# Grouping batches by adapter in the split instead of in the move out of PSUM

## What was changed

Natural tiles go whole, as one copy, from PSUM to `u_raw`, in the order of the batches. The order of the adapters is made when `u_raw` is split: for every output tile ScalarE gathers four batches (four copies) into `u_hi`, and DVE subtracts batch by batch into `u_lo`. Where each batch lies is read from a new row `u_col`; the row of positions, with its matmul and its copy, is gone. Natural tile 3's blocks and the four low parts of the first weight move from DVE to GpSimd, tile 14's move out of PSUM from ScalarE to DVE, and one high part of the first weight comes one tile earlier. TensorE waits for the first weight's low parts one by one.

```diff
-U_COLS = ROWS + (SLOTS - 1) * CH
+U_COLS = ROWS + CH
...
-TO_DVE = (11, 13)
+TO_DVE = (11, 13, 14)
...
-BY_POOL = (0, 1, 4, 6, 9, 11, 13)
+BY_POOL = (0, 1, 3, 4, 6, 9, 11, 13)
 BY_DVE = (0,) + tuple(n for n in range(NAT) if n not in BY_POOL)
-POOL_FIRST = 7
-
-
-HI_AFTER = {9: 1, 10: 3, 12: 4}
+POOL_FIRST = 8
+
+
+HI_AFTER = {8: 1, 10: 3, 12: 4}
...
             pool.wait_ge(eye_added, CHUNKS)
             for n in BY_POOL[POOL_FIRST:]:
                 block(n)
+            for c in range(CHUNKS):
+                pool.wait_ge(w_hi_ready, c + 1)
+                nc.gpsimd.tensor_tensor(chunk_of(w_lo, 0, c), chunk_of(w_raw, 0, c),
+                                        chunk_of(w_hi, 0, c).bitcast(F32), ALU.subtract).then_inc(w_split, 1)
             pool.wait_ge(meta_ready, 1)
...
             def out_of_psum(n):
-                if n == 0:
-                    act.wait_ge(pos_ready, 1)
-                at = fours(ENG.Activation, pos_row, SLOTS * n, ROWS - CH)
                 act.wait_ge(u_ready, n + 1)
+                nc.scalar.copy(u_raw[:, :, n * P:(n + 1) * P], by_chunk(u_ps[n % U_BANKS][:])).then_inc(act_moved, 1)
+
+            def high(t):
+                at = fours(ENG.Activation, u_col, SLOTS * t, ROWS)
+                if t >= U_RING:
+                    act.wait_ge(z_ready, t - U_RING + 1)
+                to = by_chunk(u_hi[:, t % U_RING, :])
                 for j in range(SLOTS):
-                    last = nc.scalar.copy(u_raw[:, :, bass.ds(at[j], CH)],
-                                          by_chunk(u_ps[n % U_BANKS][:])[:, :, j * CH:(j + 1) * CH])
-                last.then_inc(act_moved, 1)
+                    last = nc.scalar.copy(to[:, :, j * CH:(j + 1) * CH], u_raw[:, :, bass.ds(at[j], CH)])
+                last.then_inc(u_hi_ready, 1)
...
             def step(t):
                 if t + 2 < MAX_TILES:
                     hi_of(t + 2)
+                    high(t + 2)
                 z_out(t)
...
-            at = fours(ENG.Activation, pos_row, SLOTS * LAST, ROWS - CH)
+            act.wait_ge(meta_ready, 1)
+            at = fours(ENG.Activation, u_col, 0, ROWS)
             for c in range(CHUNKS // 2):
                 act.wait_ge(u_chunk_ready, c + 1)
-                for j in range(SLOTS):
-                    last = nc.scalar.copy(u_raw[:, c, bass.ds(at[j], CH)],
-                                          by_chunk(last_bank(c)[:])[:, c, j * CH:(j + 1) * CH])
-                last.then_inc(chunk_moved, 1)
+                nc.scalar.copy(u_raw[:, c, LAST * P:(LAST + 1) * P],
+                               last_bank(c)[:, c * P:(c + 1) * P]).then_inc(chunk_moved, 1)
                 if c == 0:
                     act.wait_ge(raw_end_zeroed, 1)
                     act.wait_ge(dve_moved, len(TO_DVE))
                     act.wait_ge(act_moved, len(TO_ACT))
                 act.wait_ge(chunk_moved, c + 1)
-                nc.scalar.copy(u_hi[:, 0, c * P:(c + 1) * P], u_raw[:, c, 0:P]).then_inc(u_hi_chunk, 1)
-            act.wait_ge(meta_ready, 1)
+                for j in range(SLOTS):
+                    last = nc.scalar.copy(u_hi[:, 0, c * P + j * CH:c * P + (j + 1) * CH],
+                                          u_raw[:, c, bass.ds(at[j], CH)])
+                last.then_inc(u_hi_chunk, 1)
+            act.wait_ge(dve_moved, len(TO_DVE) + 1)
+            act.wait_ge(u_hi_ready, 1)
+            high(1)
             hi_of(1)
...
             v.memset(u_raw[:, :, ROWS:U_COLS], 0.0).then_inc(raw_end_zeroed, 1)
+            emptied = mark(v.memset(meta[:], 0))
...
-            dve.wait_ge(pos_ps_ready, 1)
-            v.tensor_copy(pos_row[:], z_ps[0][0:1, 0:BATCH]).then_inc(pos_ready, 1)
...
             def out_of_psum(n):
-                at = fours(ENG.DVE, pos_row, SLOTS * n, ROWS - CH)
                 dve.wait_ge(u_ready, n + 1)
-                for j in range(SLOTS):
-                    last = v.tensor_copy(u_raw[:, :, bass.ds(at[j], CH)],
-                                         by_chunk(u_ps[n % U_BANKS][:])[:, :, j * CH:(j + 1) * CH])
-                last.then_inc(dve_moved, 1)
+                v.tensor_copy(u_raw[:, :, n * P:(n + 1) * P], by_chunk(u_ps[n % U_BANKS][:])).then_inc(dve_moved, 1)
 
             def chunk_lo(k, c):
                 v.tensor_tensor(chunk_of(w_lo, k, c), chunk_of(w_raw, k, c),
                                 chunk_of(w_hi, k, c).bitcast(F32), ALU.subtract).then_inc(w_split, 1)
 
-            def lo_first(c):
-                dve.wait_ge(w_hi_ready, c + 1)
-                chunk_lo(0, c)
-
-            def lo_of(t):
-
-                k = new_place(dve, t)
+            def columns_of(t):
+                return fours(ENG.DVE, u_col, SLOTS * t, ROWS)
+
+            def lo_of(k):
+
                 with dve.If(k > 0):
                     for c in range(CHUNKS):
                         dve.wait_ge(w_hi_ready, k * CHUNKS + (c + 1))
                         chunk_lo(k, c)
 
-            def split(t):
-                start = dve.value_load(meta[0:1, t, M_START:M_START + 1], min_val=0, max_val=ROWS - CH)
+            def low(t, at):
+                dve.wait_ge(u_hi_ready, t + 1)
                 if t >= U_RING:
                     dve.wait_ge(z_ready, t - U_RING + 1)
-                raw = u_raw[:, :, bass.ds(start, P)]
-                v.tensor_copy(by_chunk(u_hi[:, t % U_RING, :]), raw).then_inc(u_hi_ready, 1)
-                dve.wait_ge(u_hi_ready, t + 1)
-                v.tensor_tensor(by_chunk(u_lo[:, t % U_RING, :]), raw,
-                                by_chunk(u_hi[:, t % U_RING, :].bitcast(F32)), ALU.subtract).then_inc(u_split, 1)
+                to, of = by_chunk(u_lo[:, t % U_RING, :]), by_chunk(u_hi[:, t % U_RING, :].bitcast(F32))
+                for j in range(SLOTS):
+                    slot = slice(j * CH, (j + 1) * CH)
+                    last = v.tensor_tensor(to[:, :, slot], u_raw[:, :, bass.ds(at[j], CH)], of[:, :, slot], ALU.subtract)
+                last.then_inc(u_split, 1)
...
+            mark(v.tensor_copy(u_col[:], bases[:]))
...
             for n in BY_DVE[2:]:
                 block(n)
-            out_of_psum(11)
-            lo_first(0)
-            lo_first(1)
-            out_of_psum(13)
-            lo_first(2)
-            lo_first(3)
-
-
-            at = fours(ENG.DVE, pos_row, SLOTS * LAST, ROWS - CH)
+            for n in TO_DVE:
+                out_of_psum(n)
+
+
+            n_tiles = total(dve, 0, MIN_TILES, MAX_TILES)
+            new = new_place(dve, 1)
+            at = columns_of(0)
+            ahead = columns_of(1)
             dve.wait_ge(u_ready, LAST + 1)
-            for j in range(SLOTS):
-                last = v.tensor_copy(u_raw[:, halves(1), bass.ds(at[j], CH)],
-                                     by_chunk(z_ps[1][:])[:, halves(1), j * CH:(j + 1) * CH])
-            last.then_inc(dve_moved, 1)
+            v.tensor_copy(u_raw[:, halves(1), LAST * P:(LAST + 1) * P],
+                          by_chunk(z_ps[1][:])[:, halves(1), :]).then_inc(dve_moved, 1)
             dve.wait_ge(raw_end_zeroed, 1)
             dve.wait_ge(act_moved, len(TO_ACT))
             dve.wait_ge(dve_moved, len(TO_DVE) + 1)
-            raw, high = u_raw[:, :, 0:P], by_chunk(u_hi[:, 0, :])
-            v.tensor_copy(high[:, halves(1)], raw[:, halves(1)]).then_inc(u_hi_ready, 1)
+            to = by_chunk(u_hi[:, 0, :])
+            for j in range(SLOTS):
+                last = v.tensor_copy(to[:, halves(1), j * CH:(j + 1) * CH], u_raw[:, halves(1), bass.ds(at[j], CH)])
+            last.then_inc(u_hi_ready, 1)
             dve.wait_ge(chunk_moved, CHUNKS // 2)
             dve.wait_ge(u_hi_chunk, CHUNKS // 2)
-            dve.wait_ge(u_hi_ready, 1)
-            v.tensor_tensor(by_chunk(u_lo[:, 0, :]), raw, high.bitcast(F32), ALU.subtract).then_inc(u_split, 1)
-            lo_of(1)
-            n_tiles = total(dve, 0, MIN_TILES, MAX_TILES)
-
-            def step(t):
-                split(t + 1)
-                if t + 2 < MAX_TILES:
-                    lo_of(t + 2)
-
-            def step_from(t):
-                if t + 1 == MAX_TILES:
-                    return
-                with dve.If(n_tiles > t + 1):
-                    step(t)
-                    step_from(t + 1)
+            low(0, at)
+
+            def step(t, at):
+
+                low(t, at)
+                if t + 1 < MAX_TILES:
+                    ahead = columns_of(t + 1)
+                    lo_of(new_place(dve, t + 1))
+                    return ahead
+
+            def step_from(t, at):
+                with dve.If(n_tiles > t):
+                    ahead = step(t, at)
+                    if t + 1 < MAX_TILES:
+                        step_from(t + 1, ahead)
                     dve.sem_inc(ended, 1)
 
-            for t in range(MIN_TILES - 1):
-                step(t)
-            step_from(MIN_TILES - 1)
+            lo_of(new)
+            for t in range(1, MIN_TILES):
+                ahead = step(t, ahead)
```

(27 more changed lines are left out.)

## The computation

```python
# x (64, 32, 512), L0_cond_weight (8, 512, 512), L1_cond_weights (16, 32, 32)
x = x + jnp.einsum('bsi,boi->bso', x, L0_cond_weight[itok_B_3_7])
x = x + jnp.einsum('bct,bcd->bdt', x, L1_cond_weights[itok_B_0_15])
```

## The kernel as it stood

| what | value |
|---|---|
| time, median of 3 runs | 82.11 us (81.96 to 82.31) |
| the profiled execution's own time | 82.31 us |
| its span in the profile | 80.5 us |
| TensorE matmuls busy | 69.9 us (87%) |
| DVE busy | 48.5 us (60%) |
| ScalarE busy | 33.8 us (42%) |
| GpSimd busy | 20.7 us (26%) |
| chain that ended last: PE, DVE, "issue", DVEq, ACTq, ACT | 59%, 14%, 9%, 6%, 4%, 2% |
| four copies of 128x128 out of PSUM by ScalarE (L359) | 0.77 us |
| the four high parts of one weight, ScalarE (L375) | 2.18 us |
| the four low parts of one weight, DVE (L510) | 2.50 us |
| high part, low part of one output tile, DVE (L530, L532) | 0.45, 0.70 us |
| one output tile out of PSUM, ScalarE (L383) | 0.59 us |
| the twelve matmuls of one output tile, one tile to the next | 2.72 us |

### One profiled run, no edit

One profiled execution on the slowest core, in us unless ns is written; L12 is line 12 of the kernel. 1 busy time (PEld: TensorE's weight loads), 2 busy tenths in 40 slices (PEclk: granted clock), 3 DMA queues, 4 the chain that ended last, 5 costly groups with the idle time before them and its releaser, 6 DMA issues.

```text
span 80.5 us, 2134 instructions
## 1 busy us (share of the span) xinstructions
PE 69.9 (87%) x362; PEld 56.2 (70%) x362; DVE 48.5 (60%) x142; ACT 33.8 (42%) x102; POOL 20.7 (26%) x59
## 2 busy tenths in 40 slices
PE   3969759999969599789999999999999979999900
PEld 1228659999947288478888888888888748888600
DVE  3487768895996448956569655553936965550000
ACT  5103618899890492202087202228439220222020
POOL 6448873260096694029000000000000000000000
PEclk9999999999999999999999999999999999999996
DMA  0799999999999045993333443443244344135414
GB/s 0 180 367 314 376 394 373 376 404 408 411 401 360 24 106 132 273 331 87 84 78 98 104 104 92 100 118 83 71 105 122 76 108 114 46 89 143 124 25 119
DMA packets 7874, 14.74 MB, mean 183 GB/s; under 512 B 1648, under 2 KB 1840, under 8 KB 7856
## 3 DMA queue, kind: packets, MB, share of 16 engines
q1 hardware_dynamic: 7280, 13.12, 51.2%
q0 software_dynamic: 288, 1.05, 4.3%
q10 hardware_dynamic: 288, 0.39, 1.4%
HBM read 9.84 MB, written 4.72 MB: 181 GB/s over the span
## 4 chain that ended last, share of the span: by engine, by line
PE 59%; DVE 14%; issue 9%; DVEq 6%; ACTq 4%; ACT 2%
PE z_ps L661 15%; PE z_ps L662 15%; PE z_ps L666 15%; PE u_ps L624 10%; PE u_ps L606 3%; DVE w_lo L510 3%; ACT z_tile L383 2%; ACTq L387 2%; DVE blocks L200 2%; DVEq L526 2%; DVE u_raw L505 2%; DVE u_hi L530 1%; ACTq L180 1%; DVEq L180 1%; DVE u_lo L532 1%
## 5 line engine op out<-in xcount | busy, mean ns | idle before, releaser
L661 PE MATMUL z_ps<-w_hi,u_hi 128*128 (+1 forms) x72 | 28.5, 396 | 3.0 <-DVE w_lo L510 2.0
L662 PE MATMUL z_ps<-w_lo,u_hi 128*128 (+1 forms) x72 | 28.1, 390 | 0.0
L383 ACT COPY z_tile<-z_ps 128x512 f32<-128x512 f32 x18 | 10.5, 586 | 32.9 <-PE z_ps L666 32.9
L666 PE MATMUL z_ps<-w_hi,u_lo 128*128 (+1 forms) x72 | 19.3, 389 | 0.0
L661 PEld LDWEIGHTS z_ps<-w_hi,u_hi 128*128 128x128 f32 x72 | 13.5, 188 | 7.7 <-issue 3.6
L624 PE MATMUL u_ps<-blocks,x_all 128*128 128x128 f32 x122 | 14.5, 278 | 2.2 <-DVE blocks L200 2.2
L624 PEld LDWEIGHTS u_ps<-blocks,x_all 128*128 128x128 f32 x122 | 13.9, 192 | 2.9 <-issue 1.6
L530 DVE CAST u_hi<-u_raw 128x512 fp32r x17 | 7.7, 451 | 13.4 <-issue 10.8
L666 PEld LDWEIGHTS z_ps<-w_hi,u_lo 128*128 128x128 f32 x72 | 13.5, 188 | 2.8
L662 PEld LDWEIGHTS z_ps<-w_lo,u_hi 128*128 128x128 f32 x72 | 13.5, 188 | 2.6
L510 DVE TENSOR_TENSOR w_lo<-w_raw,w_hi (+1 forms) x20 | 12.9, 701 | 3.2 <-ACT w_hi L375 2.8
(11 more groups left out here) (68 smaller groups left out, 17.1 us busy)
## 6 DMA issues: line engine op xcount, KB each, us to landing
out<-z_tile SPq DMA_DIRECT2D x66, 64.0 KB, 1.6
x_all<-x SPq DMA_DIRECT2D x16, 256.0 KB, 5.3
w_raw<-w SPq DMA_DIRECT2D x6, 512.0 KB, 7.1
w_raw<-w SPq DMA_DIRECT2D x4, 256.0 KB, 5.5
w_raw<-w POOLq DMA_DIRECT2D x2, 512.0 KB, 4.7
out<-z_tile ACTq DMA_DIRECT2D x6, 64.0 KB, 1.9
tab_sb<-tab SPq DMA_DIRECT2D x1, 272.0 KB, 3.0
eye_sb<-eye SPq DMA_DIRECT2D x1, 64.0 KB, 4.8
```

The costliest lines, as they stand in the source:

```text
L383: nc.scalar.copy(z_tile[:, t % Z_RING, :], z_ps[t % 2][:]).then_inc(z_copied, 1)
L661: nc.tensor.matmul(z_ps[t % 2][:], u_hi[:, u, of], chunk_of(w_hi, k, c), start=(c == 0), stop=False)
L662: nc.tensor.matmul(z_ps[t % 2][:], u_hi[:, u, of], chunk_of(w_lo, k, c), start=False, stop=False)
L666: last = nc.tensor.matmul(z_ps[t % 2][:], u_lo[:, u, of], chunk_of(w_hi, k, c), start=False, stop=(c == CHUNKS - 1))
```

## A guess before measuring

The prediction took TensorE to bound the kernel, with 18 output tiles at 2.72 us each. Gains of 4.1 us and charges of 1.8 us gave 82.1 - 4.1 + 1.8 = 79.8 us, between 78.4 and 81.7.

## Measured

New time over old: 1.0163, so slower.

The changed kernel takes 83.51 us (median of 4 runs, 82.86 to 83.79) against 82.03 us for the kernel before beside it (81.93 to 82.31): a ratio of the means of 1.0163, with a 95% interval of 1.0092 to 1.0234. It is slower, by about 1.6%. The profiled execution took 83.75 us, with a span of 81.9 us (before 80.5 us). The mean granted clock of TensorE was 0.992 of full speed (2.4 GHz) before and 0.987 after, and in both it was 1.00 in every stretch read up to the output copy of tile 15 (71.04 and 70.8 us), so it explains nothing of this.

What follows compares the result with a forecast made beforehand.

Steps and rivals of the forecast that it cites:

- this term: ScalarE's end: gathers for nonexistent tiles 18 and 19 run ahead of the last two output copies; charged 1.5 us.
- 1.6 us for the stretch before the first output tile: Start: 1.4 us from TensorE's waits for DVE's blocks, 0.2 us from the position row leaving the early chain.
- 2.5 of the 3.0 us: TensorE's waits for low and high parts, 2.0 and 1.0 us, at the start and tiles 3 and 14; 2.5 counted gone.
- I charge 0.3 us: Tile 0: GpSimd's last low part ready at 23.3 us, wanted near 23.2 us; little lost, 0.3 us charged.
- the prediction said 21.8: Start of the products: tile 0 would start near 21.8 us.
- this wait gone: Tile 3: TensorE's wait for the next weight's low parts, among the 3.0 us of which 2.5 were counted gone.
- The wait at tile 14: Tile 14: TensorE's wait for the next weight's low parts, among the 3.0 us of which 2.5 were counted gone.
- The rival of the prediction: Weight changes: ScalarE exceeds 2.72 us per tile, TensorE waits about 1.5 us at each of three; 84.0 us; slower given 0.09.

## Review

### Why the prediction was wrong

The prediction was 79.8 us, a gain of 2.3 us; measured were 83.51 us, a loss of 1.5 us.

**The main cause of the loss is ScalarE's end.** The number of output tiles lies in a register, and a step of ScalarE's loop gathers the rounded high parts `u_hi` for the tile two ahead without asking it. So ScalarE gathers for tiles 18 and 19, which do not exist, ahead of its last two output copies. From tile 15's output copy to the last one it takes 7.35 us instead of 5.75. With these gathers left out alone this is 5.72 us again, and the kernel takes 81.84 us, no slower than the kernel before (ratio 0.9976, interval 0.9927 to 1.0026). The prediction had this term right: it charged 1.5 us.

**The gain at the start was mis-sized, and this is the step that failed.** The prediction counted 1.6 us for the stretch before the first output tile, and took 2.5 of the 3.0 us that TensorE waited for DVE's high and low parts as gone; it charged 0.3 us for the work given to GpSimd. That is 3.8 us net, and up to tile 15 only 0.2 us arrived. Of the 3.0 us of waits 2.6 us are still there (1.4 for DVE's high parts in tile 0, 1.2 for low parts at tile 3): 0.4 us gained where 2.5 were counted. The prediction put at nothing that DVE is slowed by GpSimd beside it, and that ScalarE's gathers now stand ahead of the second weight. Term by term:

- Before the products. The multiplications of the natural tiles (the 16 tiles of the second step, which the kernel takes first) end at 21.91 instead of 22.82 us, 0.9 us earlier where 1.6 were counted. The blocks' wait did fall, by 2.0 us in the traces, but 0.8 us returned as a wait for the load of a natural tile. That wait differs from one execution to the next: in the profiled executions of the four experiments it was 0.3, 0.2, 0 and 0.3 us, and these multiplications ended at 21.16 to 21.74 us, 1.1 to 1.7 us earlier than before. So this term was about right, and the 0.8 us are partly bad luck of the profiled execution. Tile 0 started 1.43 us earlier, near 22.5 us; the prediction said 21.8.
- "I charge 0.3 us" for GpSimd. The prediction asked only when GpSimd's low parts would be ready (1.27 us each, the 1.3 us that it estimated). It did not ask what GpSimd's longer work does to DVE beside it. DVE's four high parts of tile 0 took 1.70 us beside GpSimd's additions and 0.58 us when GpSimd was made to wait; that one wait brought the kernel from 83.51 to 82.13 us (from 1.0163 to 0.9991 of the kernel before beside it), of which 1.1 us lie between tile 0 and tile 15 (47.16 instead of 48.29 us) and the rest in an earlier start of tile 0. The Trainium skill, "SBUF — State Buffer", section "SBUF: two separate sides", says that DVE and GpSimd share one pair of ports under an exclusive lock: a DVE instruction that runs in a mode with two ports, or that has two inputs in SBUF while the GpSimd instruction reads SBUF, cannot run beside it, and whichever starts later is blocked for the whole instruction of the other. The traces agree: with DVE's register loads moved forward, one high part of 128x64 lasted 1.28 us beside a low part of GpSimd that lasts 1.27 us, and ended 0.05 us after it. That a high part, with its one input, runs in such a mode was not read from any run.
- DVE's register loads. The columns of four batches per tile and the loads for the loop were set between the move of natural tile 14 and that of the last one: 1.39 us of idle time, 0.20 us with the loads moved forward. The prediction did not price them. Moving them alone brought only 0.7 us (82.84 us), since DVE then ran into GpSimd's last low part.
- ScalarE's order. Its gathers for tiles 1 and 2 now come ahead of tile 0's output copy and of the second weight's high parts, which start at 30.29 instead of 27.93 us. TensorE so waits 1.19 us at tile 3, where it waited 0.75 us; the prediction had this wait gone. The gathers for tile 1 wait for DVE's high parts of tile 0, and 2.09 us of idle time lie between them and those for tile 2. In that time ScalarE's sequencer shows three register loads (of the number of tiles, the next weight and the columns, 0.28 to 0.31 us each, from 27.33 to 28.89 us with the steps that belong to them); moving them was not tested. The wait at tile 14 (0.57 us) did go.

The last three points are links of one chain, and the traces show that it sets the start of tile 3 (times in us):

| kernel | natural tiles' multiplications end | DVE's high parts of tile 0 end | tile 3 starts |
|---|---|---|---|
| before | 22.82 | 24.85 | 34.48 |
| changed | 21.91 | 25.51 | 34.88 |
| without the gathers for tiles that do not exist | 21.55 | 25.20 | 34.66 |
| DVE's register loads early | 21.74 | 24.98 | 34.35 |
| GpSimd idle during DVE's high parts | 21.16 | 23.64 | 33.00 |
| all three | 21.51 | 23.76 | 33.14 |

In the four executions of the new order in which TensorE waits at tile 3, it starts 9.36 to 9.38 us after DVE's high parts end; the chain runs over ScalarE's gathers for tiles 1 and 2, the second weight's high parts and its low parts on DVE. In the fifth (without the needless gathers) TensorE ran at half clock for a while behind its halt, came to tile 3 without a wait, and lost nothing by it: 9.46 us. So TensorE's halt of 1.44 us in tile 0 is a sign of the cost, and the cost itself is that DVE's high parts end late. None of the edits shortens the 9.4 us, and even with all three the stretch from the natural tiles to tile 3 takes 11.6 us, as long as before (11.7). In the kernel before, ScalarE made the second weight's high parts right behind tile 0's output copy and no gather came ahead of them.

**The rival of the prediction did not come.** It held that ScalarE would exceed 2.72 us per tile at weight changes and that TensorE would wait about 1.5 us at each of three, 84.0 us in all (79.8 and three times 1.5 are 84.3). TensorE runs without a wait from tile 3 to tile 15, the last three weight changes among it: there four gathers take 0.90 us, and before 10 of the 18 output copies ScalarE is the one that waits for TensorE. At the first weight change, tile 3, TensorE did wait 1.19 us, but by the late start told above: with GpSimd made to wait it was 0.36 us. That the time came near 84 us all the same is no support for this rival.

With the three edits together the kernel takes 80.37 us, 2.5% less than the kernel before. So the idea of the change pays for these inputs, and these costs hid it. The profiled executions with and without the three edits lie 3.3 us apart: 1.6 us at the end (5.72 instead of 7.35 us) and 1.7 us up to tile 3 (33.14 instead of 34.88 us), of which 0.4 us are the earlier end of the natural tiles, which none of the edits explains.

### What to carry to other kernels

When work moves to another engine, price what it does to its neighbours in time, not only when it is ready: look in the trace for small DVE instructions that stretch while GpSimd is busy. When a loop looks ahead by some steps and its length is known only on the chip, the last steps still pay for work nobody uses, and they pay where nothing hides it. Registers loaded between a last input and the work on it are on the path; load them where the engine waits anyway. And before a halt of the busiest engine is counted as a gain, look at its next wait: here TensorE waits again three tiles later, for a chain over DVE and ScalarE, and only what shortens that chain brings time.

### What the runs showed of the hardware

- A 128x64 high part (float32 from SBUF) on DVE took 183 to 195 ns with GpSimd idle, 468 to 515 ns beside 128x128 additions on GpSimd, and 1227 and 1280 ns beside its 128x512 subtraction (1.27 us). Eight 128x128 subtractions on DVE took 3.81 us beside GpSimd's additions, 1.70 us without. In the kernel before, where DVE's subtractions were 128x512, the longest beside such additions took 0.94 us instead of 0.69, and an addition beside it 0.91 instead of 0.45 us. Four pieces of 128x128 took 1.98 us beside additions and 0.90 us without: cut in four, the same work lost 1.1 us, and whole 0.25 us at worst, though at another moment of the kernel.
- Work from SBUF costs ScalarE more too: four gathers of 128x128 take 0.90 us from SBUF, where four copies of the same size out of PSUM took 0.77 to 0.84 us in the kernel before, and one copy of 128x512 out of PSUM 0.59 us. The Trainium skill, "VectorE: DVE Perf Modes", in its section on the TRN2 errata, names a fixed extra latency per instruction of ScalarE and VectorE for work from SBUF; these durations agree in direction.
- The granted clock of TensorE fell to 0.50 (1.2 GHz) between 26 and 28 us in one execution, behind a halt of 1.48 us; in the changed kernel's own profile it stayed at 1.00 behind a halt of 1.44 us.
- Whether one order of GpSimd's additions and DVE's low parts avoids both waits was not tried.
